# A four-stage diffusion block on one core: early products of the QR stage in smaller pieces, set-up of two attention stages spread over two engines

**Profiler page.** The page is one execution under the profiler, slowest core; times in us unless marked ns, Lnnn a source line. Parts: engine busy times, 40 slices in busy tenths (PEclk is TensorE's granted clock), DMA queues, the critical chain, the costliest instruction groups (busy, mean ns, idle before and its releaser), DMA issues. The chain is left out here.

```text
span 1625.7 us, 37859 instructions
## 1 busy us (share of the span) xinstructions
PE 1371.7 (84%) x13177; PEld 1079.3 (66%) x13177; DVE 1119.9 (69%) x3181; ACT 768.4 (47%) x1751; POOL 652.4 (40%) x1001
## 2 busy tenths in 40 slices
PE   6797688888867956988887795899998799999998
PEld 3675376677656844666665684677776588888777
DVE  5786799999957956898986675588886533233322
ACT  2364222222212316988885232789987333333331
POOL 0256244444432316777773231345443322222220
PEclk9988899999997975999999797699999899999999
DMA  3700211111111010000000101000000000000000
GB/s 117 246 2 29 92 14 18 16 17 18 16 19 59 1 51 9 2 1 0 0 2 2 59 0 59 2 2 0 0 1 3 0 8 8 4 4 8 8 8 15
DMA packets 88367, 37.37 MB, mean 23 GB/s; under 512 B 71215, under 2 KB 84595, under 8 KB 87223
## 3 DMA queue, kind: packets, MB, share of 16 engines
q1 hardware_dynamic: 87334, 33.51, 8.0%
q10 hardware_dynamic: 930, 2.50, 0.4%
HBM read 30.65 MB, written 5.35 MB: 22 GB/s over the span
## 5 line engine op out<-in xcount | busy, mean ns | idle before, releaser
L1316 DVE TENSOR_REDUCE a_rmax<-bank 128x8 f32<-128x1024 f32 x128 | 156.5, 1223 | 29.8 <-PE bank L1090 26.7
L807 POOL TENSOR_TENSOR h_pv_prod<-h_pv_prod,h_v 128x1728 f32<-128x1728 f32 x32 | 111.3, 3477 | 157.6 <-ACT h_pv_prod L874 157.6
L843 PE MATMUL bank<-h_pv_prod,ident 128*128 128x160 f32 x1024 | 149.9, 306 | 2.2 <-POOL h_pv_prod L807 2.2
L843 PEld LDWEIGHTS bank<-h_pv_prod,ident 128*128 128x128 f32 x1024 | 144.9, 195 | 4.1 <-DVE h_out L952 2.7
L1798 PE MATMUL bank<-w_main,m_hid 128*128 128x144 f32 x1024 | 147.3, 299 | 0.0
L1844 ACT ACTIVATE m_hid<-bank 128x512 f32<-128x512 f32 x144 | 85.5, 598 | 123.5 <-PE bank L1783 123.4
L1196 ACT ACTIVATE a_pt<-bank 128x512 f32<-128x512 f32 x256 | 136.5, 581 | 7.4 <-PE bank L1101 6.5
L1798 PEld LDWEIGHTS bank<-w_main,m_hid 128*128 128x128 f32 x1024 | 133.5, 195 | 9.7 <-issue 0.8
L1904 DVE SCALAR_TENSOR_TENSOR m_upd<-bank,m_wts,m_upd 128x144 f32<-128x144 f32 x96 | 30.8, 363 | 133.4 <-PE bank L1798 133.4
L1297 POOL TENSOR_TENSOR a_stack<-a_rest,a_stack 128x144 bf16<-128x144 f32 x128 | 57.4, 471 | 98.7 <-ACT a_stack L1247 98.7
L1546 ACT ACTIVATE m_hid<-bank 128x512 f32<-128x512 f32 (+1 forms) x80 | 47.7, 597 | 98.7 <-PE bank L1458 98.7
(11 more groups left out here) (390 smaller groups left out, 3904.3 us busy)
## 6 DMA issues: line engine op xcount, KB each, us to landing
gate_all<-gates_dram SPq DMA_DIRECT2D x6, 2304.0 KB, 8.5
x_all<-in_x SPq DMA_DIRECT2D x1, 2304.0 KB, 9.7
turned<-h_out SPq DMA_DIRECT2D x32, 72.0 KB, 5.7
h_y<-turned SPq DMA_DIRECT2D x32, 72.0 KB, 1.9
out<-x_all SPq DMA_DIRECT2D x8, 288.0 KB, 2.4
gate_all<-in_skew SPq DMA_DIRECT2D x1, 2048.0 KB
x_all<-in_ada SPq DMA_DIRECT2D x1, 1296.0 KB
w_main<-in_main ACTq DMA_DIRECT2D x1, 1226.0 KB
```

What stands on the lines that cost most here:

```text
L807: return eng.tensor_tensor(pv_prod[:, u, k, :, 0:DH], pv_prod[:, u, k, :, DH].unsqueeze(3).to_broadcast([P, n, H, DH]), vv[:, u, k.start * ...
L843: mm = nc.tensor.matmul(b_sum[w][:, 0:H * (DH + 1)], ident[:, :], pv_prod[:, w, k, :, :].rearrange("p h d -> p (h d)"), start=(k == 0), st ...
L1316: nc.vector.tensor_reduce(rmax[:, 8 * half:8 * half + 8].rearrange("p (j c) -> p c j", c=2), s_pair, AX.X, ALU.max).then_inc(S["max_done"], 1)
```

**Timings so far.**

| what | value |
|---|---|
| median of three executions | 1626.68 us (1621.21 to 1626.74) |
| profiled execution, its time | 1627.51 us |
| its span | 1625.7 us |
| its mean granted TensorE clock | 0.928 of full speed |
| busy share PE, DVE, ACT, POOL | 84%, 69%, 47%, 40% |
| span 591 to 603 us (set-up of attention 1) | PE busy 0.00 us, DVE busy 10.12 us, granted clock 0.50 |
| span 997 to 1009 us (set-up of attention 2) | PE busy 0.00 us, DVE busy 10.21 us, granted clock 0.50 |
| fill of `va` and of `stack` (2048 elements of 4 bytes per partition each), on VectorE, each | 1.76 us |

**Computes.**

```python
# x: [B=32, T=128, D=144], cond: [32, 144]
x = rotation_adapter(x, cond, P, W, b)          # L0: U = qr(P) (144 x 64); v = silu(cond) @ W.T + b;
                                                # R = expm(skew(v)) per sample; x += (x U R - x U) U^T
for l in range(3):                              # L1, L2, L3 (16 heads of 9, MLP of 576)
    ada = silu(cond) @ ada_w[l] + ada_b[l]      # shift, scale, gate of attention and of MLP
    x = x + gate * attention(modulate(norm(x), shift, scale))
    x = x + gate * mlp(modulate(norm(x), shift, scale))   # L3: 4 experts, top 2
```

**Patch.** In the front stage the early products (behind pivots 9, 10, 12 and 13) become twelve pieces, one behind each of pivots 9 to 20; the modulations are transposed in four pieces behind pivots 23, 24, 26 and 27, into bank 1 and no longer into banks 4 and 5, and copied out at 25 and 28; the exponential's products start at pivot 24 instead of 20, so that 8 of the 176 part products are left for after the last pivot. Two tiles of the exponential take space inside another tile. The table `pick` is built once, on POOL in the front stage, and no longer in each attention. In attention 1 and 2 the block of set-up is gone: POOL fills `stack` and `va` ahead of its own steps, VectorE fills `hn_st`, `at1` and `neg` (and the small ones of the RMS stage) ahead of its own.

```diff
-                x2 = tsb("x2", [P, PAIRS, R])
-                xx2i = tsb("xx2i", [P, PAIRS, R])
+                x2 = early_t[:, 3072:4096].rearrange("p (q j) -> p q j", j=R)
+                xx2i = early_t[:, 2048:3072].rearrange("p (q j) -> p q j", j=R)
 
...
-                FIRST = 20
+                FIRST = 24
...
-                        pool.wait_ge(stacked, 6)
+                        nc.gpsimd.memset(pick[:, :, :], 0.0).then_inc(stacked, 1)
+                        for n, r in enumerate(range(0, P, 32)):
+                            pool.wait_ge(stacked, 7 + n)
+                            nc.gpsimd.tensor_copy(pick[r:r + H, :, :], ident[r:r + H, r:r + H].unsqueeze(2).to_broadcast([H, H, T])).then_inc(stacked, 1)
+                        pool.wait_ge(stacked, 11)
                         pool.wait_ge(rep_set, 3)
                         pool.wait_ge(ada_ev, 2)
...
-                            if i in (10, 11):
-                                act.wait_ge(raw_mm, i - 9)
-                                nc.scalar.copy(araw[:, i - 10, :], pair45[:, (i - 10) * 512:(i - 9) * 512]).then_inc(raw_ev, 1)
-                            if i in (13, 14):
-                                x = i - 13
+                            if i in (13, 17):
+                                x = (i - 13) // 4
+                                act.wait_ge(raw_mm, x + 1)
+                                nc.scalar.copy(araw[:, x, :], pair45[:, x * 512:(x + 1) * 512]).then_inc(raw_ev, 1)
+                            if i in (19, 21):
+                                x = (i - 19) // 2
                                 rows = slice(0, (P, 2 * B)[x])
                                 act.wait_ge(ada_mm, x + 1)
                                 nc.scalar.copy(gts[rows, x, :], bank[6 + x][rows, 2 * D:3 * D]).then_inc(gate_ev, 1)
                                 nc.scalar.copy(adac[rows, x, :], bank[6 + x][rows, 0:2 * D]).then_inc(ada_ev, 1)
-                            if i in (16, 17):
-                                m = i - 16
-                                if i == 16:
-                                    act.wait_ge(modt_mm, 2)
-                                    act.wait_ge(rep_set, 3)
+                            if i in (25, 28):
+                                m = (i - 25) // 3
+                                act.wait_ge(modt_mm, m + 1)
+                                act.wait_ge(rep_set, 3)
                                 for s in range(2):
-                                    src = bank[4 + m][:, s * 192:(s + 1) * 192].rearrange("p (l w b) -> p l w b", l=L, w=2)
+                                    src = bank[1][:, s * 192:(s + 1) * 192].rearrange("p (l w b) -> p l w b", l=L, w=2)
                                     dst = (mod, modt)[m][:, :, s::2, :]
...
-                                    pe.wait_ge(mod_ev, 4)
+                                    pe.wait_ge(raw_ev, 2)
+                                    pe.wait_ge(ada_ev, 2)
...
-                            if i in (9, 10):
-                                x = i - 9
+                            if 9 <= i < 17:
+                                x, c, k = (i - 9) // 4, (i - 9) // 2 % 2, (i - 9) % 2
                                 if i == 9:
                                     pe.wait_ge(sc_done, 2)
                                     pe.wait_ge(skew_in, 32)
-                                for k, (sc, sk) in enumerate(((sc0, sk0), (sc1, sk1))):
-                                    for n in range(4):
-                                        cols = slice((4 * x + n) * 512, (4 * x + n + 1) * 512)
-                                        mm = nc.tensor.matmul(pair45[n * B:(n + 1) * B, x * 512:(x + 1) * 512], sc[:, :], sk[:, cols], start=k == 0, stop=k == 1)
-                                mm.then_inc(raw_mm, 1)
-                            if i in (12, 13):
-                                x = i - 12
-                                if i == 12:
+                                sc, sk = ((sc0, sk0), (sc1, sk1))[k]
+                                for n in range(4):
+                                    o = (4 * x + n) * 512 + c * 256
+                                    mm = nc.tensor.matmul(pair45[n * B:(n + 1) * B, x * 512 + c * 256:x * 512 + (c + 1) * 256], sc[:, :], sk[:, o:o + 256], start=k == 0, stop=k == 1)
+                                if c and k:
+                                    mm.then_inc(raw_mm, 1)
+                            if 17 <= i < 21:
+                                x, k = (i - 17) // 2, (i - 17) % 2
+                                if i == 17:
                                     pe.wait_ge(ada_in, 32)
-                                for k, (sc, wa) in enumerate(((sc0, ada0), (sc1, ada1))):
-                                    for n in range((4, 2)[x]):
-                                        l, half = (4 * x + n) // 2, n % 2
-                                        mm = nc.tensor.matmul(bank[6 + x][n * B:(n + 1) * B, 0:3 * D], sc[:, :], wa[:, l, half * 3 * D:(half + 1) * 3 * D], start=k == 0, stop=k == 1)
-                                mm.then_inc(ada_mm, 1)
-                            if i == 15:
-                                pe.wait_ge(raw_ev, 2)
-                                pe.wait_ge(ada_ev, 2)
-                                pe.wait_ge(rep_done, 4)
-                                for m in range(2):
-                                    for s in range(2):
-                                        for x in range(2):
-                                            rows = (P, 2 * B)[x]
-                                            o = s * 192 + x * P
-                                            src = tail_rep[0:rows, x, s, :, :].rearrange("p k f -> p (k f)") if m else adac[0:rows, x, s * D:s * D + P]
-                                            mm = nc.tensor.transpose(bank[4 + m][:, o:o + rows], src, ident[0:rows, 0:rows])
+                                sc, wa = ((sc0, ada0), (sc1, ada1))[k]
+                                for n in range((4, 2)[x]):
+                                    l, half = (4 * x + n) // 2, n % 2
+                                    mm = nc.tensor.matmul(bank[6 + x][n * B:(n + 1) * B, 0:3 * D], sc[:, :], wa[:, l, half * 3 * D:(half + 1) * 3 * D], start=k == 0, stop=k == 1)
+                                if k:
+                                    mm.then_inc(ada_mm, 1)
+                            if i in (23, 24, 26, 27):
+                                m, s = (i - 23) // 3, (i - 23) % 3
+                                if i == 23:
+                                    pe.wait_ge(ada_ev, 2)
+                                    pe.wait_ge(rep_done, 4)
+                                if i == 26:
+                                    pe.wait_ge(mod_ev, 2)
+                                for x in range(2):
+                                    rows = (P, 2 * B)[x]
+                                    o = s * 192 + x * P
+                                    src = tail_rep[0:rows, x, s, :, :].rearrange("p k f -> p (k f)") if m else adac[0:rows, x, s * D:s * D + P]
+                                    mm = nc.tensor.transpose(bank[1][:, o:o + rows], src, ident[0:rows, 0:rows])
+                                if s:
                                     mm.then_inc(modt_mm, 1)
 
...
                             if g == 0:
                                 pe.wait_ge(x_in, 16)
+                                pe.wait_ge(mod_ev, 4)
...
-                with nc.Block() as block:
-                    @block.vector
-                    def _(dve):
-                        nc.vector.memset(hn_st[:, :, :, :], 0.0).then_inc(S["set_done"], 1)
-                        nc.vector.memset(at1[:, :], 1.0).then_inc(S["set_done"], 1)
-                        nc.vector.memset(va[:, :, :, :], 0.0).then_inc(S["set_done"], 1)
-                        nc.vector.memset(stack[:, :, :, :, :], 0.0).then_inc(S["set_done"], 1)
-                        nc.vector.memset(neg[:, :, :], 0.0).then_inc(S["set_done"], 1)
-                        nc.vector.memset(pick[:, :, :], 0.0).then_inc(S["set_done"], 1)
-                        if rms:
-                            for s in range(2):
-                                nc.vector.tensor_scalar(gq[:, s * H:(s + 1) * H], gain[:, 2 + s:3 + s].to_broadcast([P, H]), DH ** 0.5, None, ALU.mult).then_inc(S["set_done"], 1)
-                            nc.vector.memset(guess[:, 0:1], -0.5 * math.log(2.0) * (257 - 127 + 0.043)).then_inc(S["set_done"], 1)
-                            nc.vector.memset(guess[:, 1:2], 1.5).then_inc(S["set_done"], 1)
-                        set_before = 0 if rms else 12
-                        dve.wait_ge(S["set_done"], set_before + 6)
-                        nc.vector.memset(va[:, :, :, DH:DH + 1], 1.0).then_inc(S["set_done"], 1)
-                        for r in range(0, P, 32):
```

(21 more changed lines are left out.)

**Effect.** New time over old: 0.9885, so faster.

The changed kernel takes 1607.03 us (median of four executions, 1605.87 to 1607.72) against 1626.71 us before (1621.21 to 1628.07): a ratio of 0.9885, 95% interval 0.9861 to 0.9908, that is 15.0 to 22.6 us less.

The account below looks back on a forecast made before the run. The prediction took the front stage's pivot chain and VectorE's set-up at the start of attention 1 and 2 as the limits: 1626.7 - 6.5 - 17 = 1603 us, between 1596 and 1612 us.

Parts of the forecast that it names:

- POOL's fills: Start of attention 1 and 2: POOL fills 4096 elements per partition in 5 to 6 us, with about 4 us free.
- the forecast 17: Start of attention 1 and 2: chain starts 10 us earlier, 1.5 given back, so 8.5 us per stage, 17 for both.
- 1.5 us given back: Start of each attention: POOL's fills outlast their about 4 us of room, so 1.5 us of the 10 us are lost.
- The forecast's way to a slower time: POOL's fills over 20 us per stage, late load of x and weights stalls pivots' tail: 1635 us; slower by over 0.5%: 0.01.
- I count 6.5 us of gain: Front stage: the gain after earlier pivots, with the exponential's last products, POOL's final sum and the gates' write-out ending the stage.
- The step's first half: Front-stage pivots: early products in pieces fit TensorE's waits, modulation pieces lose 2 us, the rest 1; pivots some 8 us earlier.
- the 1.5 us that the forecast gave TensorE per pivot: Front-stage pivots: TensorE waits about 1.5 us per pivot, so a quarter block of 0.95 us fits nearly whole.
- Its second half: Front stage: exponential's products start four pivots later by count, so at about the same time; they and POOL's final sum end it.

**Why the prediction was right, and where a step of it failed.**

The forecast was 1603 us (1596 to 1612) out of 1626.7, from 6.5 us in the front stage and 8.5 us in each of two attentions. Measured: 1607.03 us, so the total held. The terms did not all hold.

**Main cause: the start of attention 1 and 2.** Before the change VectorE alone prepared tables for 11.35 us while every other engine stood still. The forecast said that this length comes off the end one for one, but for what POOL's own fills keep. In the trace POOL's first subtraction, the instruction in which the new chain and POOL's fills meet, comes 6.2 and 5.9 us after the start instead of 13.9 and 13.9: 7.7 and 8.0 us less, 15.8 of the forecast 17. Three kernels say what this is made of, each by the same distance, from the first fill to POOL's first subtraction:

- With nothing but the construction of the table `pick` moved to the front stage, where POOL is idle, the starts took 8.1 and 8.5 us, 11.3 us less in all, and the kernel 1613.75 us against 1624.97, 11.2 us less.
- With the rest of the change as well, so without a block of their own, but with all remaining fills on VectorE, they took 7.3 and 7.2 us, another 2.0 us less in all; that kernel took 1608.44 us against 1624.76.
- With the fills of `stack` and `va` on POOL, as in the change, they took 6.2 and 5.9 us, another 2.4 us less.

So `pick` is the larger part, 11.2 of the 19.7 us by which the whole change shortens the kernel, and sharing the rest over two engines is worth little. With the attention part alone the kernel took 1610.84 us against 1624.97; with the front part alone 1624.59 against 1624.76, a ratio of 0.9994 (0.9984 to 1.0004).

**POOL's fills.** Forecast: 5 to 6 us, taking 4096 elements at a pace between VectorE's fills (3.5 us) and POOL's sums (10 us), and 1.5 us given back. They took 5.6 us in all, but not for that reason: POOL's pace was VectorE's (1.80 us for 2048 elements against 1.76), and `stack` was filled as 4096 elements of 2 bytes (3.51 us), so that 6144 elements were filled and not 4096. That the time lay in the forecast's bracket is luck. With that fill written in 4-byte elements it took 1.80 instead of 3.51 us, all of POOL's fills 3.9 us, and each start shrank by another 1.7 us.

What the forecast left out is that POOL's fills hold VectorE back: its first two tensor-scalar instructions (0.18 us together before) took 3.03 us in attention 1, and the normalisation (0.34 us before) 3.25 us in attention 2, both until POOL's fill of `stack` had ended. The normalisation thus came 3.5 us after the start in attention 1 and not 1.2. It cost little here: POOL had to wait 0.74 us for this chain in attention 1, and not at all in attention 2, where its own fills ended later. The Trainium skill, "SBUF — State Buffer", section "Who interferes with whom", says that VectorE in a 2-port mode, which `tensor_scalar` can enter, and GpSimd exclude each other from a shared pair of ports for a whole instruction; the trace agrees, 3.03 and 3.25 us against 0.18 and 0.34, but in one kernel the hold went on for 5.03 us, over three fills in a row.

The forecast's way to a slower time, fills of over 20 us per stage and 1635 us, was not near: 5.6 us. Its 1635 is not worked out from its terms.

**The step that failed: "I count 6.5 us of gain" in the front stage.** The stage ended 2.3 us earlier in the trace (the same stage without the change ended 1.6 us earlier in one other kernel's trace), and the front part alone changes the time by between 2.6 us less and 0.6 us more. The step's first half was right: in pieces the early products cost nothing (2.00 us per pivot with a piece of 1.08 us behind each), the longer ones 1.9 us over three pivots, and pivot 20 came 8.6 us earlier, where 8 was forecast. There was less room than the 1.5 us that the forecast gave TensorE per pivot, though: its waits were 0.43 and 0.53 us, and a piece of 1.08 us just fills them: TensorE's instructions lie end to end there.

Its second half, that the exponential starts at about the same time and the rest follows, did not hold: the exponential's first product came at 63.75 us instead of 59.46. The forecast missed two consequences of the new order. First, the raw products are now complete later (their store starts at 40.7 us, not 33.4) while ScalarE's weight loads come earlier (42.8 us, not 52.5). The reload of the raw products, which had landed before these loads were issued, now runs among them: 11.7 us instead of 4.4. VectorE waits 3.9 us for it behind its update of pivot 23, TensorE 5.4 us within pivot 24. Pivot 24 had opened 9.1 us earlier than before; pivot 25 opens only 3.1 us earlier. Issuing the loads six pivots later brought the reload down to 5.5 us and the end of the stage from 156.3 to 151.1 us.

Second, the factorisation's tail now lies beside POOL's split of the weights, and VectorE instructions with two inputs in SBUF took 1.09 instead of 0.25 us and 0.92 instead of 0.22. The same section of that Trainium skill page says that a VectorE instruction with two SBUF inputs contends with a GpSimd instruction that reads SBUF; these two rows agree. The last update of the factorisation came 3.7 us earlier, the gates' write-out only 2.3. That write-out ends the stage, as forecast; POOL's final sum, which the forecast named beside it, does not: it ended 3.5 us later than before (154.9 us), and the stage 2.3 us earlier.

**What made up for part of it.** The forecast gain was 23.5 us. The front stage brought 4.2 us less and the two starts 1.2 us less, yet only 3.8 us are missing in the medians. The rest is in parts whose code did not change: 4.0 us between the two profiled executions, which lie 2.3 us further apart than the medians. From each attention's first subtraction to the next stage and the end the trace of the changed kernel is 2.5 and 2.6 us shorter. In attention 2 it goes with TensorE's clock. The windows (start:end, length, busy time and count of PE, PEld, DVE, ACT and POOL, granted clock, transfer share, GB/s) of the kernel before, 10 us after its first subtraction:

```profile
1021.00:1031.00 10.00, 8.55 (x61) 6.05 (x59) 6.55 (x15) 6.22 (x14) 3.39 (x7) 0.50 0.00 0
```

of the changed kernel, as long after its own:

```profile
1002.00:1012.00 10.00, 6.66 (x72) 4.57 (x70) 7.92 (x17) 7.32 (x16) 4.61 (x10) 0.90 0.00 0
```

of the one with the late weight loads:

```profile
996.00:1006.00 10.00, 8.55 (x60) 6.05 (x59) 6.58 (x15) 6.25 (x14) 3.38 (x7) 0.50 0.00 0
```

and of the one with the front part alone, whose attention is that of the kernel before:

```profile
1021.50:1031.50 10.00, 7.64 (x64) 5.45 (x62) 6.71 (x15) 6.64 (x15) 3.55 (x8) 0.67 0.00 0
```

0.50 is the lower of the clock's two levels, 1.2 GHz; 0.90 is mostly the upper, 2.4 GHz. TensorE had stood still for 16.7 us before attention 2 in the kernel before and for 8.6 us in the changed one. The shorter rest is not shown to be the cause: TensorE had rested the same 8.6 us in the kernel with late weight loads, whose window reads 0.50, and the front part alone, which leaves the attentions as they were, reads 0.67, as four more of the kernels do. From the first subtraction to the last stage the changed kernel took 254.6 us, the seven others 255.7 to 257.3, the front part alone 256.3. In attention 1, from the first subtraction to the next attention's first fill, the kernel before took 391.9 us, the changed one 389.4, and the front part alone 390.1. So at least part of these 5.1 us comes and goes without the change.

So the total came out within 4 us of the forecast because the two starts, the larger term, held to 1.2 us, and because a part of the 4.2 us that the front stage lost was made up elsewhere, which nobody had forecast and which is luck. What stays open: why the attention part alone gives 14.1 us by the medians where the whole change gives 19.7 and the front part 0.2. 3.0 us of that are in its longer starts; the intervals of the ratios (10.9 to 16.2 us and 15.0 to 22.6 us) overlap.

**What to carry to other kernels.**

Set-up in a block of its own is a chain of its full length: first take out what does not depend on the stage (here 11 of some 16 us), and only then share out the rest (here 2.4 us), since the fills of one engine can hold up the other's first real work. Write POOL's fills in 4-byte elements, whatever the tile's type. When work is moved in time, list the transfers that it triggers and those that stay: here a reload of 512 KB slid behind loads of 2.5 MB, and 6 us of the 9.1 won were gone before the next pivot. And read a difference of 1 or 2 us in a stage from more than one trace: in seven of the eight kernels the same code of attention 2 differed by 1.7 us.

**What the runs showed of the hardware.**

- POOL's fill of zeros goes by elements: 4096 of 2 bytes took 3.51 us, 2048 of 2 bytes (`pick`) 1.80, 2048 of 4 bytes also 1.80, 1408 of 4 bytes 1.27 to 1.39, 576 of 4 bytes 0.63 to 0.75. VectorE's fill of the same `stack` was issued in 4-byte words and took 1.76. The Trainium skill, "VectorE: DVE Perf Modes", section "Zero memsets can be issued as uint32 (trn2)", says that the time of a fill goes by elements whatever the type, and that on VectorE one of zeros can be issued in 4-byte elements. VectorE's fills agree (1024 such words of `pick` took 0.91 us, 2048 of `stack` 1.76), and the runs show the pace by elements on POOL too, where the fill was left in 2-byte elements.
- A VectorE fill beside POOL's fill is not held (0.27 us for `hn_st` in both kernels, beside POOL or alone); a tensor-scalar from SBUF is. How long differs with the same instructions: 3.25 us through one fill, 5.03 us through three.
- ScalarE's issuing of its weight loads left 6.0 to 7.2 us between two of its computing instructions in the eight kernels, and TensorE, which needed the second, waited 2.7 to 4.2 us.
- A reload of two halves of 256 KB took 4.2 to 4.4 us to land where no weight loads ran beside it (three kernels), and 11.4 to 12.1 us beside 2.5 MB of another queue's loads (four kernels; in the changed kernel these were issued from 3 us before it on).
